# Batch 0's attention inputs prepared on the engines: selection matmuls in place of DMA copies, and a layer norm in batch order

## The chip, the cores and the metric

The kernel runs on one core of one Trainium2 chip. The metric is the device time of one execution in microseconds (us); the times below are medians of timed runs. The core has five engines with queues of their own: TensorE (PE, matrix products; PEld is its weight load), VectorE (DVE), ScalarE (ACT), GpSimd (POOL) and SyncE (SP, which here only issues DMA transfers). They wait for each other through semaphores. Matrix products go to PSUM, eight banks of 128 partitions by 512 f32 values; all else works on SBUF.

## What is computed

A hybrid block on `x` of shape (4, 512, 128), in three layers with residuals:

```
x = x + linear_attention_block(layernorm(x))     # rms norm, causal conv, decay scan, gates, feed-forward
x = x + moe(layernorm(x))                        # 8 experts, the best 2 chosen by token 0 of each batch
x = x + relative_attention(layernorm(x))         # 16 heads of 8, 512 x 512 scores, relative keys and values
x = x + moe(layernorm(x))                        # the same experts once more
```

The part that matters here is the third line. Its scores are

```
s[l, m] = (q[l] . k[m] + q[l] . rel_k[clip(m - l)]) / sqrt(8)
```

for each of 16 heads, with a softmax over `m`, and a second relative table in the values.

## The kernel before

All activations lie transposed, 128 features on the partitions and 4 batches of 512 tokens along the row: `X` is the running sum, `XN` the normalised copy. `experts` and `layer_norm` run over four batches, operation by operation: four matmuls that average over the features, four subtractions on DVE, four squares on ACT, four more averaging matmuls, four logarithms and four exponents on ACT (the inverse root), four scalings on DVE. `bank(half, b)` names PSUM bank `4 * half + b`.

The third layer works through `STEPS` = 64 steps, 16 in a batch, each of 32 query positions with all 16 heads in four rows of scores. A step (`scores`, line 478) multiplies the head-masked queries `QKD` with the keys (`KF`, and `KC` with the last relative key added, for keys far away) and then, on the same banks, the position-masked queries `QR` with the relative keys `RK` (line 513, called the position matmuls in this document). DVE takes the maximum of each row, ACT exponentiates, GpSimd normalises (line 363), TensorE transposes (line 528) and multiplies with the values.

`QR` needs each head's eight query features copied to eight places of partitions, one for each of eight neighbouring positions, and masked by `own_pos` so that a partition keeps only its own position. In the kernel before the copies go through memory for every batch: SyncE writes `QB` (Q with its bias, line 239) to `q_all`, waits for that, and issues 16 transfers (two for each of `MASKS` = 8 copies, line 248) that read a head's rows eight times over. For batch 0 they land in `PROB`, which is free before the loop; DVE masks four of them (line 996), GpSimd the other four (`place`, line 353). For batches 1 to 3 they land in `XN[:, 0, :]` while the loop runs on the batch before, and GpSimd masks them one in a step.

Ahead of the loop, in program order: `experts(0, 1)`; the layer norm of all four batches (`layer_norm(2, 0)`); on TensorE a wait for tables and for a memset of bank 6 (line 918); the projections of batch 0 (`project_piece`); on DVE `keep_piece` (bias added, out of PSUM) and `finish_piece` (`QKD`, `KC`, `VC` from `QB`, `KF`, `VP`). Nothing schedules this: each engine runs its instructions in the order of the code.

Of the kernel before, what the change touches and what calls it, by code (L numbers as in the profile page):

```python
# [96 lines left out]
def hybrid_block(nc, x_in, weights_in, decay_in, bq_in, bk_in, bv_in, wo_in, relk_in, relv_in, out):  # L97
    ctx = ExitStack()
    with ctx:
# [82 lines left out]
        def seen(ap, dims, offset=0):  # L182
# [9 lines left out]
          proj q_out qs_first qs_second qs_in pieces qr_dve qr proj_out tables ov_zero scores max prob inv norm tr pt_act pt_dve or_ orm ov acc ovs y2 xo wo_zero wo_in stored""".split()  # L192
# [4 lines left out]
        block = ctx.enter_context(nc.Block())  # L197

# [14 lines left out]
        def _(sp):  # L213
# [19 lines left out]
            for b in range(NB):  # L233
                sp.wait_ge(S["proj_out"], len(PIECES) * b + 1)
                if b:
                    sp.wait_ge(S["qs_first"], 16 * MASKS)
                    sp.wait_ge(S["qs_second"], 16 * MASKS)
                    sp.wait_ge(S["qs_in"], 2 * 16 * MASKS * (b - 1)) if b > 1 else None
                sp.dma_start(q_all, QB[:, :]).then_inc(S["q_out"], 16)
                sp.wait_ge(S["q_out"], 16 * (b + 1))  # L240
                for m in range(MASKS):
                    k, i = m // HPR, m % HPR
                    if b:
                        sp.wait_ge(S["qr"], HPR + MASKS * (b - 1) + m)
                    to = XN[:, 0, :] if b else PROB[:, k, i, :]
                    for u in range(2):
                        head = HPR * (2 * k + u) + i
                        sp.dma_start(to[PAIR * u:PAIR * (u + 1), :],
                                     bass.AP(tensor=q_all.tensor, offset=head * HD * SEQ, ap=[[0, GQ], [SEQ, HD], [1, SEQ]]))\
                            .then_inc(S["qs_in" if b else "qs_second" if k else "qs_first"], 16)  # L250
# [8 lines left out]
        def _(pool):  # L259
# [83 lines left out]
            residual(0, "x1", 0)  # L343
            residual(1, "xn", 0)

            def place(b, k, i):

                if b == 0:
                    pool.wait_ge(S["qs_second"], 16 * MASKS)
                else:  # L350
                    pool.wait_ge(S["qs_in"], 2 * 16 * (MASKS * (b - 1) + HPR * k + i + 1))
                src = PROB[:, k, i, :] if b == 0 else XN[:, 0, :]
                pool.tensor_tensor(QR[:, b % 2, k, :, i, :], src.rearrange("p (t q) -> p t q", q=GQ),  # L353
                                   seen(own_pos[:, :], [[0, SEQ // GQ], [1, GQ]]), ALU.mult).then_inc(S["qr"], 1)

            pool.wait_ge(S["tables"], TABLES)
            for i in range(HPR):
                place(0, 1, i)
# [12 lines left out]
        def _(pe):  # L371
# [28 lines left out]
            def experts(n, half):  # L400
# [17 lines left out]
                for b in range(NB):  # L418
                    pe.wait_ge(S["map"], NB * n + b + 1)
                    pe.matmul(bank(half, b), expert_map[:, b, :], XN[:, b, :], start=True, stop=True).then_inc(S["y_mm"], 1)  # L420

# [31 lines left out]
            experts(0, 1)  # L453
            layer_norm(2, 0)


# [21 lines left out]
            def scores(n):  # L478
# [9 lines left out]
                if i == 0:  # L488
                    pe.wait_ge(S["pieces"], (b + 1) * len(PIECES))
# [15 lines left out]
                if i == 0:  # L505
                    pe.wait_ge(S["qr_dve"], HPR)
                    pe.wait_ge(S["qr"], HPR + MASKS * b)
# [86 lines left out]
            for to, kind in zip((0, 1, 7), PIECES):  # L594
                project_piece(0, kind, to)
# [36 lines left out]
        def _(act):  # L632
# [96 lines left out]
            layer_norm(2, 0)  # L729
# [36 lines left out]
        def _(dve):  # L766
# [94 lines left out]
            def gates(n, half):  # L861
# [40 lines left out]
                combine(of(X), of(X), lambda b: bank(half, b), ALU.add, "moe", ("pre", NB * (n + 1)), ("y_mm", NB * n))  # L902
# [12 lines left out]
            layer_norm(2, 0)  # L915


            dve.memset(ps[:, 6, :], 0.0).then_inc(S["ov_zero"], 1)

            def keep_piece(b, kind, src, done):  # L920
# [6 lines left out]
                elif kind == "q":  # L927
                    if b:
                        dve.wait_ge(S["q_out"], 16 * b)
# [133 lines left out]
```

## Time and profile before

| what | value |
| --- | --- |
| median of 3 timed runs | 700.3 us (697.37 to 702.49) |
| profiled execution | 704.61 us |
| its span, first to last instruction | 702.9 us |
| mean granted TensorE clock | 0.938 |
| busy: PE, DVE, ACT, POOL | 584.4, 460.4, 351.6, 364.4 us |

The profile is that of one execution. The chain of waits is followed back from the last instruction: at each step to what released it, or to the instruction ahead of it on its engine. A granted clock of 1.00 is 2.4 GHz, 0.50 is 1.2 GHz. The attention loop fills the span from 198 us to about 668 us.

### The profile page before, as it was taken

To read this page: it belongs to the slowest core of one execution; us is meant where nothing else is said; L and a number is where in the kernel's file an instruction comes from. 1 tells how busy PE (TensorE), PEld (TensorE's weight loads), DVE (VectorE), ACT (ScalarE), POOL (GpSimd) and SP (SyncE) were. 2 spreads that over 40 slices of the span, in tenths; PEclk is the share of its full clock that TensorE was granted. 3 is DMA by queue.
4 is the path that set the end of the run, shared out by engine and by line. 5 is a ranking of instruction groups with operands and counts; after the bars stand their busy time and mean duration, and the time that the engine had idled before them with its cause. 6 is when DMAs were issued, how large, how long until landed. Compare 5 with 4: busy or idle time off the path is not lost.

```text
span 702.9 us, 22652 instructions
## 1 busy us (share of the span) xinstructions
PE 584.4 (83%) x9932; PEld 361.7 (51%) x9932; DVE 460.4 (65%) x1009; ACT 351.6 (50%) x802; POOL 364.4 (52%) x356
## 2 busy tenths in 40 slices
PE   3623969757168999999999999999999999999746
PEld 1201424343045665667666567666566676656615
DVE  1699853455347876676867657787767777766363
ACT  1952573404036555465665556656546566545240
POOL 4591450020066668565676765667756566555130
PEclk9976999969569999999999999999999999999986
DMA  6032000000400011100101100001110000000001
GB/s 170 0 60 122 1 4 0 0 1 15 119 1 17 18 48 32 33 3 4 33 19 46 32 19 3 7 29 35 45 33 3 4 3 3 4 2 3 3 1 60
DMA packets 7506, 18.17 MB, mean 26 GB/s; under 512 B 1146, under 2 KB 1208, under 8 KB 7152
## 3 DMA queue, kind: packets, MB, share of 16 engines
q1 hardware_dynamic: 6960, 16.54, 7.6%
q8 instruction: 79, 1.29, 0.8%
q0 software_dynamic: 448, 0.17, 0.6%
q14 instruction: 19, 0.16, 0.1%
HBM read 14.58 MB, written 2.16 MB: 24 GB/s over the span
## 4 chain that ended last, share of the span: by engine, by line
PE 75%; DVE 13%; ACT 4%; issue 3%; DMA 3%; SPq 1%; POOL 1%; DVEq 0%; POOLq 0%
PE ps L528 17%; PE ps L513 13%; PE ps L484 10%; PE ps L569 9%; PE ps L552 7%; PE ps L383 2%; PE ps L578 2%; PE ps L585 2%; PE ps L386 2%; PE ps L415 2%; DVE XN L776 2%; PE ps L445 2%; PE ps L450 1%; PE ps L446 1%; DVE QVK L788 1%
## 5 line engine op out<-in xcount | busy, mean ns | idle before, releaser
L363 POOL TENSOR_TENSOR PROB<-PROB,inv_sum 128x512 f32<-128x512 f32 x256 | 262.0, 1040 | 164.5 <-DVE inv_sum L964 164.5
L734 ACT ACTIVATE PROB<-ps,neg_max 128x512 f32<-128x512 f32 x256 | 174.4, 684 | 115.0 <-DVE neg_max L960 115.0
L960 DVE TENSOR_REDUCE neg_max<-ps 128x1 f32<-128x512 f32 x256 | 172.7, 678 | 14.6 <-PE ps L513 13.2
L970 DVE COPY PT<-ps 128x512 f32<-128x512 f32 x128 | 88.5, 691 | 91.0 <-PE ps L528 89.0
L528 PE MATMUL ps<-ident,PROB 128*128 128x128 f32 x1024 | 140.8, 280 | 3.8 <-DVE PT L970 1.7
L528 PEld LDWEIGHTS ps<-ident,PROB 128*128 128x128 f32 x1024 | 111.4, 141 | 57.3 <-POOL PROB L363 31.0
L741 ACT ACTIVATE PT<-ps 128x512 f32<-128x512 f32 x128 | 76.0, 594 | 106.0 <-PE ps L528 104.9
L513 PE MATMUL ps<-RK,QR 64*32 64x512 f32 (+11 forms) x2048 | 99.6, 491 | 16.5 <-POOL QR L353 16.5
L513 PEld LDWEIGHTS ps<-RK,QR 64*32 64x32 f32 x2048 | 32.0, 107 | 74.5 <-issue 70.6
L552 PE MATMUL ps<-PT,RV 128*32 128x64 f32 x3328 | 54.9, 220 | 7.8 <-issue 5.2
L964 DVE RECIPROCAL inv_sum<-row_sum 128x1 f32<-128x1 f32 x256 | 40.2, 157 | 29.3 <-ACT PROB L734 29.3
L569 PE MATMUL ps<-PT,VP 128*8 128x128 f32 x1664 | 57.2, 273 | 1.0 <-issue 1.0
L484 PE MATMUL ps<-KF,QKD 32*128 32x512 f32 (+11 forms) x512 | 57.0, 506 | 0.0
L552 PEld LDWEIGHTS ps<-PT,RV 128*32 128x32 f32 x3328 | 49.0, 110 | 14.5 <-issue 14.5
L341 POOL TENSOR_TENSOR X<-X,XN 128x512 f32<-128x512 f32 x12 | 17.3, 1472 | 64.5 <-DVE XN L776 64.5
L734 ACT ACTIVATION_READ_ACCUMULATOR PROB<-ps,neg_max 128x1 f32 x256 | 50.3, 197 | 0.0
L978 DVE TENSOR_TENSOR ORM<-ps,own_rel 128x256 f32<-128x256 f32 x128 | 45.4, 416 | 7.1 <-PE ps L552 7.1
L569 PEld LDWEIGHTS ps<-PT,VP 128*8 128x8 f32 x1664 | 39.3, 89 | 11.2 <-issue 11.2
L484 PE MATMUL ps<-KC,QKD 32*128 32x352 f32 (+10 forms) x352 | 30.5, 397 | 7.4 <-ACT PT L741 4.1
L353 POOL TENSOR_TENSOR QR<-XN,own_pos 128x512 f32<-128x512 f32 x24 | 30.8, 1283 | 0.0
L353 POOL TENSOR_TENSOR QR<-PROB,own_pos 128x512 f32<-128x512 f32 x4 | 4.9, 1262 | 47.8 <-DMA PROB<-q_all 47.8
L484 PEld LDWEIGHTS ps<-KF,QKD 32*128 32x128 f32 x512 | 23.6, 189 | 8.5 <-ACT PT L741 3.4
(163 smaller groups left out, 608.3 us busy)
## 6 DMA issues: line engine op xcount, KB each, us to landing
XN<-q_all SPq DMA_DIRECT2D x48, 128.0 KB
RV<-relv_all SPq DMA_DIRECT2D x1, 2560.0 KB, 13.1
PROB<-q_all SPq DMA_DIRECT2D x16, 128.0 KB
WL<-weights_in SPq DMA_DIRECT2D x1, 1060.0 KB, 10.5
X<-x_in SPq DMA_DIRECT2D x4, 256.0 KB, 4.2
q_all<-QB SPq DMA_DIRECT2D x4, 256.0 KB, 2.2
out<-X SPq DMA_DIRECT2D x4, 256.0 KB, 2.5
W<-weights_in SPq DMA_DIRECT2D x1, 708.5 KB, 13.3
```

The costliest lines, as they stand in the source:

```text
L363: pool.tensor_tensor(prob, prob, inv_sum[:, n % 2, r:r + 1].to_broadcast([P, SEQ]), ALU.mult).then_inc(S["norm"], 1)
L484: pe.matmul(ps[:, bank_of(n, r), at:to], QKD[rows, b % 2, STEP // GQ * i:STEP // GQ * (i + 1), :, :].rearrange("p t h q -> p (t h q)"), ke ...
L513: m = pe.matmul(ps[QUAD * g:QUAD * (g + 1), bank_of(n, r), 0:far], QR[rows, b % 2, r // 2, STEP // GQ * i + g, :, :].rearrange("p h q -> p ...
L528: m = pe.transpose(ps[:, to, c * P:(c + 1) * P], PROB[:, t % 2, r, c * P:(c + 1) * P], ident[:, :])
L552: m = pe.matmul(ps[QUAD * j:QUAD * (j + 1), 7, at:at + RGROUP], RV[:, y0 * HD:(y0 + RQ) * HD], seen(PT[:, h % SLOTS, c, 0, 0:1], [[2 * P, ...
L569: m = pe.matmul(ps[QUAD * j:QUAD * j + HD, 6, r * BLOCK:(r + 1) * BLOCK], v[:, par, c, HPR * r + j, :], seen(PT[:, one, c, r, 0:1], [[apar ...
L734: act.activation(PROB[:, n % 2, r, :], ps[:, bank_of(n, r), :], ACT.Exp, bias=neg_max[:, n % 2, r:r + 1], accum_out=row_sum[:, n % 2, r:r ...
L741: act.activation(PT[:, t // 2 % SLOTS, :, r, P * (t % 2):P * (t % 2 + 1)], ps[:, 2 * PAIRS[n % 3][2] + r % 2, :].rearrange("p (c q) -> p c ...
L960: dve.tensor_reduce(neg_max[:, n % 2, r:r + 1], ps[:, bank_of(n, r), :], AX_X, ALU.max, negate=True).then_inc(S["max"], 1)
L964: dve.reciprocal(inv_sum[:, n % 2, r:r + 1], row_sum[:, n % 2, r:r + 1]).then_inc(S["inv"], 1)
L970: dve.tensor_copy(PT[:, t // 2 % SLOTS, :, r, P * (t % 2):P * (t % 2 + 1)], ps[:, 2 * PAIRS[n % 3][2] + r % 2, :].rearrange("p (c q) -> p ...
L978: dve.tensor_tensor(seen(ORM[:, 0, 0:1], [[RQ * P // QUAD, HALF // STEP * 2], [BLOCK, NH], [1, RQ]], offset=RQ * j + HALF * (h % 2)), ps[: ...
```

## The change

For batch 0 alone, three things:

- Q's copies are made by TensorE. GpSimd writes eight selection tables of 128x128 (`selection(m)`, in a part of `PT` that is free before the loop) as copies of columns of the identity; `select(m)` multiplies table `m` with `QB` into PSUM, and DVE masks the result into `QR` (`mask(m)`). SyncE's transfers start with batch 1.
- The layer norm is taken apart (`mean`, `variance`, `square`, `root`, `weighted`, `centred`, `scaled`), so that batch 0 is scaled first, its three projections follow, and the rest of batches 1 to 3 stands between the projections and the selections.
- `QKD`, `KC` and `VC` of batch 0 are made by GpSimd instead of DVE, the memset of bank 6 moves behind the masks, and the first step's key matmuls now wait for the masks as well.

```diff
@@ SyncE
-            for b in range(NB):
+            for b in range(1, NB):
                 sp.wait_ge(S["proj_out"], len(PIECES) * b + 1)
...
@@ GpSimd
             residual(0, "x1", 0)
+            for m in range(MASKS):
+                pool.tensor_copy(selection(m), seen(ident[:, :], [[QUAD, 2], [0, GQ], [1, HD]], offset=PAIR * (m // HPR) + HD * (m % HPR)))\
+                    .then_inc(S["select"], 1)
+
             residual(1, "xn", 0)
...
             pool.wait_ge(S["tables"], TABLES)
+            pool.wait_ge(S["proj_out"], 1)
             for i in range(HPR):
-                place(0, 1, i)
+                m = pool.tensor_scalar(QKD[:, 0, :, i, :], QB[:, :].rearrange("p (t q) -> p t q", q=GQ), own_head[:, i:i + 1], None, ALU.mult)
+            m.then_inc(S["finished"], 1)
+            pool.wait_ge(S["proj_out"], 2)
+            pool.tensor_scalar(KC[:, 0, :], KF[:, 0, :], relk_last[:, 0:1], None, ALU.add).then_inc(S["finished"], 1)
+            pool.wait_ge(S["proj_out"], 3)
+            pool.tensor_tensor(VC[:, 0, :, :, :], VP[:, 0, :, :, :], seen(relv_last[:, :], [[0, NCHUNK], [0, NH], [1, HD]]),
+                               ALU.add).then_inc(S["finished"], 1)
@@ TensorE
-            experts(0, 1)
-            layer_norm(2, 0)
-
+            experts(0, 1, lambda b: mean(0) if b == 1 else mean(1) if b == 3 else None)
+            variance(0)
+            mean(2)
+            mean(3)
+            variance(1)
...
                 if i == 0:
-                    pe.wait_ge(S["pieces"], (b + 1) * len(PIECES))
+                    if b:
+                        pe.wait_ge(S["pieces"], b * len(PIECES))
+                    else:
+                        pe.wait_ge(S["finished"], len(PIECES))
+                        pe.wait_ge(S["qr_dve"], MASKS)
...
+            def select(m):
+
+                if m == 0:
+                    pe.wait_ge(S["select"], MASKS)
+                    pe.wait_ge(S["dev"], 3 * NB)
+                    pe.wait_ge(S["proj_out"], 1)
+                elif m < NROW:
+                    pe.wait_ge(S["proj_out"], m)
+                else:
+                    pe.wait_ge(S["qr_dve"], m - NROW + 1)
+                pe.matmul(ps[:, (m + NROW - 1) % NROW, :], selection(m), QB[:, :], start=True, stop=True).then_inc(S["copied"], 1)
+
+            pe.wait_ge(S["xn"], NB + 1)
+            pe.wait_ge(S["dev"], 2 * NB + 3)
+            for to, kind in enumerate(PIECES):
+                project_piece(0, kind, to)
+            select(0)
+            variance(2)
+            select(1)
+            variance(3)
+            for m in range(2, MASKS):
+                select(m)
             pe.wait_ge(S["rv_in"], 16)
             pe.wait_ge(S["rk_in"], 16 * 2)
-            pe.wait_ge(S["tables"], TABLES)
             pe.wait_ge(S["ov_zero"], 1)
...
@@ ScalarE
-            layer_norm(2, 0)
...
+            square(0)
+            square(1)
+            root(0)
+            square(2)
+            square(3)
+            root(1)
+            root(2)
+            root(3)
@@ VectorE
-            layer_norm(2, 0)
-
-
-            dve.memset(ps[:, 6, :], 0.0).then_inc(S["ov_zero"], 1)
...
+            weighted(0)
+            weighted(1)
+            centred(0)
+            weighted(2)
+            weighted(3)
+            centred(1)
+            centred(2)
+            centred(3)
+            scaled(0)
...
-            for k, (src, kind) in enumerate(zip((0, 1, 7), PIECES)):
-                keep_piece(0, kind, src, k)
+            def mask(m):
+                dve.wait_ge(S["copied"], m + 1)
+                dve.tensor_tensor(QR[:, 0, m // HPR, :, m % HPR, :], ps[:, (m + NROW - 1) % NROW, :].rearrange("p (t q) -> p t q", q=GQ),
+                                  seen(own_pos[:, :], [[0, SEQ // GQ], [1, GQ]]), ALU.mult).then_inc(S["qr_dve"], 1)
+
             for k, kind in enumerate(PIECES):
-                finish_piece(0, kind, k)
-            dve.wait_ge(S["qs_first"], 16 * MASKS)
-            for i in range(HPR):
-                dve.tensor_tensor(QR[:, 0, 0, :, i, :], PROB[:, 0, i, :].rearrange("p (t q) -> p t q", q=GQ),
-                                  seen(own_pos[:, :], [[0, SEQ // GQ], [1, GQ]]), ALU.mult).then_inc(S["qr_dve"], 1)
+                keep_piece(0, kind, k, k)
+                if k == 0:
+                    scaled(1)
+            dve.wait_ge(S["relk_out"], 16)
+            mask(0)
+            scaled(2)
+            mask(1)
+            scaled(3)
+            for m in range(2, MASKS):
+                mask(m)
+            dve.wait_ge(S["lnv"], 2 * NB + 3)
+            dve.memset(ps[:, 6, :], 0.0).then_inc(S["ov_zero"], 1)
```

TensorE's order from the expert outputs (`XN,expert_map`) to the first step's key matmuls (`KC,QKD`), before; `X,averager` are means, `SQ,averager` variances, `XN,W` and `W,XN` the projections:

```order
L420 MATMUL ps<-XN,expert_map 128x512 [waits s_map] x4
L383 MATMUL ps<-X,averager 128x512 [waits s_moe] x4
L386 MATMUL ps<-SQ,averager 128x512 [waits s_sq] x4
L463 MATMUL ps<-XN,W 128x512 [waits s_ov_zero,s_tables,s_wo_in,s_rk_in,s_rv_in]
L463 MATMUL ps<-XN,W 128x512
L461 MATMUL ps<-W,XN 128x128 x4
L484 MATMUL ps<-KC,QKD 128x352 [waits s_pieces]
```

Means and variances now stand between the expert outputs, two variances move behind the projections, and the eight selections (`QB,PT`) are new. The same place on TensorE after the change, from the last two expert outputs on:

```order
L428 MATMUL ps<-XN,expert_map 128x512 [waits s_map] x2
L466 MATMUL ps<-X,averager 128x512 [waits s_moe]
L470 MATMUL ps<-SQ,averager 128x512 [waits s_sq]
L466 MATMUL ps<-X,averager 128x512 [waits s_moe] x2
L470 MATMUL ps<-SQ,averager 128x512 [waits s_sq]
L484 MATMUL ps<-XN,W 128x512 [waits s_dev,s_xn]
L484 MATMUL ps<-XN,W 128x512
L482 MATMUL ps<-W,XN 128x128 x4
L623 MATMUL ps<-QB,PT 128x512 [waits s_proj_out,s_dev,s_select]
L470 MATMUL ps<-SQ,averager 128x512 [waits s_sq]
L623 MATMUL ps<-QB,PT 128x512 [waits s_proj_out]
L470 MATMUL ps<-SQ,averager 128x512 [waits s_sq]
```

Behind it come the other six selections and then the key matmuls, which wait for `s_finished`, `s_qr_dve` and `s_ov_zero`. DVE from the first scaling on (`XN,T` is a scaling, `ps,own_pos` a mask) after the change:

```order
L989 TENSOR_TENSOR XN<-XN,T 128x512 [waits s_rstd]
L1012 TENSOR_SCALAR QB<-ps,bias_q 128x512 [waits s_proj]
L989 TENSOR_TENSOR XN<-XN,T 128x512 [waits s_rstd]
L1008 TENSOR_SCALAR KF<-ps,bias_k 128x512 [waits s_proj]
L1014 TENSOR_TENSOR VP<-ps,bv_row 128x512 [waits s_proj]
L1074 TENSOR_TENSOR QR<-ps,own_pos 128x64x8 [waits s_copied,s_relk_out]
L989 TENSOR_TENSOR XN<-XN,T 128x512 [waits s_rstd]
L1074 TENSOR_TENSOR QR<-ps,own_pos 128x64x8 [waits s_copied]
L989 TENSOR_TENSOR XN<-XN,T 128x512 [waits s_rstd]
L1074 TENSOR_TENSOR QR<-ps,own_pos 128x64x8 [waits s_copied] x6
L1089 MEMSET ps 128x512 [waits s_lnv]
L1042 TENSOR_REDUCE neg_max<-ps 128x1 [waits s_scores] x2
```

Before, the four scalings stood together, with the memset right behind them and the masks at the end. GpSimd's rows ahead of the loop after the change, from the first residual on:

```order
L342 TENSOR_TENSOR X<-X,XN 128x512 [waits s_x1] x4
L346 COPY PT<-ident 128x128 x8
L342 TENSOR_TENSOR X<-X,XN 128x512 [waits s_xn] x4
L360 TENSOR_SCALAR QKD<-QB,own_head 128x64x8 [waits s_proj_out,s_tables]
L360 TENSOR_SCALAR QKD<-QB,own_head 128x64x8 x3
L363 TENSOR_SCALAR KC<-KF,relk_last 128x512 [waits s_proj_out]
L365 TENSOR_TENSOR VC<-VP,relv_last 128x512 [waits s_proj_out]
```

The eight copies and the last four of these rows are new; four masks from `PROB` are gone.

## Rows read from the trace of the kernel before

**Rows 1.** Chain of waits in time order, 156 to 198 us: start, us, what.
```profile
156.61 3.44 PE ps L420 x8
160.05 3.43 PE ps L383 x8
...
166.95 0.69 ACT T L645
167.64 0.53 ACT T L651
168.19 2.50 DVE XN L776 x4
...
170.79 0.50 DVE ps L918
...
171.53 1.46 PE ps L463 x2
...
173.80 2.01 DMA q_all<-QB
175.83 0.59 SPq L248
...
184.39 0.57 SPq L248
...
185.00 7.77 DMA PROB<-q_all
...
192.91 4.93 POOL QR L353 x4
...
197.97 1.32 PE ps L513 x32
```

**Rows 2.** Busy time by stage: from:to, length, busy us (instructions) of each engine.
```profile
core 0: us, PE busy (x) PEld busy (x) DVE busy (x) ACT busy (x) POOL busy (x), PEclk, DMA share, GB/s
...
156.60:171.50 14.90, 10.31 (x25) 4.22 (x23) 8.48 (x13) 7.40 (x13) 0.00 (x0) 1.00 0.00 0
...
180.00:198.00 18.00, 1.53 (x20) 0.75 (x14) 2.50 (x4) 0.00 (x0) 4.92 (x4) 0.50 0.35 93
198.00:205.00 7.00, 7.00 (x83) 4.20 (x84) 3.73 (x9) 2.89 (x8) 4.03 (x4) 0.50 0.01 2
```

**Rows 3.** Chain of waits over the span: a DVE row recurring once a batch.
```profile
228.29 1.32 DVE ORM L978 x4
...
343.38 1.42 DVE ORM L978 x4
...
458.17 1.48 DVE ORM L978 x4
```

**Rows 4.** Timeline of DVE, keeping V out of PSUM: start, us, instruction, [idle before].
```profile
176.10 0.69 DVE L932 TENSOR_TENSOR VP<-ps,bv_row 128x512 f32<-128x512 f32 x1 [0.61 <-PE ps L461]
```

**Rows 5.** Timeline: GpSimd's two residuals, and DVE's scalings beside the second.
```profile
93.19 4.93 POOL L341 TENSOR_TENSOR X<-X,XN 128x512 f32<-128x512 f32 x4
...
138.15 4.63 DVE L776 TENSOR_TENSOR XN<-XN,T 128x512 f32<-128x512 f32 x4 [3.62 <-ACT T L651]
138.92 6.19 POOL L341 TENSOR_TENSOR X<-X,XN 128x512 f32<-128x512 f32 x4 [40.81 <-DVE XN L776]
```

**Rows 6.** Groups of GpSimd by shape: count | busy us, mean ns | idle before.
```profile
L363 POOL TENSOR_TENSOR PROB<-PROB,inv_sum 128x512 f32<-128x512 f32 x256 | 262.0, 1040 | 164.5 <-DVE inv_sum L964 164.5
...
L312 POOL TENSOR_SCALAR gated_B<-H,WL 128x512 f32<-128x512 f32 x6 | 10.8, 1803 | 0.0
```

**Rows 7.** Timeline of TensorE at the start of the loop, 198 to 211 us.
```profile
201.02 0.69 PE L484 MATMUL ps<-KF,QKD 32*128 32x192 f32 x2
...
204.48 2.53 PE L528 MATMUL ps<-ident,PROB 128*128 128x128 f32 x12
...
209.11 0.77 PE L484 MATMUL ps<-KC,QKD 32*128 32x288 f32 x8 [1.18 <-ACT PT L741]
...
210.18 0.99 PE L513 MATMUL ps<-RK,QR 64*32 64x224 f32 x32
```

More of the change, by code:

```diff
@@ L191, in hybrid_block @@
           lg_mm lg top g_e top_2 rows g_mm cols gated map_mm map y_mm moe
-          proj q_out qs_first qs_second qs_in pieces qr_dve qr proj_out tables ov_zero scores max prob inv norm tr pt_act pt_dve or_ orm ov acc ovs y2 xo wo_zero wo_in stored""".split()
+          proj q_out qs_in select copied finished pieces qr_dve qr proj_out tables ov_zero scores max prob inv norm tr pt_act pt_dve or_ orm ov acc ovs y2 xo wo_zero wo_in stored""".split()
         S = {n: sem("s_" + n) for n in names}
@@ L197, in hybrid_block, with selection @@
         block = ctx.enter_context(nc.Block())
+        def selection(m):
+            return seen(PT[:, 2, 0, 0, 0:1], [[1, P]], offset=P * m)
         def bank(half, b):
@@ L398, in project, with experts @@
                     pe.matmul(bank(half, b), weight, moving(b), start=True, stop=True).then_inc(S[done], 1)
-            def experts(n, half):
+            def experts(n, half, between=None):
                 pe.wait_ge(S["xn"], NB * (1 + 2 * n))
@@ L420, in experts @@
                     pe.matmul(bank(half, b), expert_map[:, b, :], XN[:, b, :], start=True, stop=True).then_inc(S["y_mm"], 1)
+                    if between:
+                        between(b)
             layer_norm(0, 0)
@@ L452, in _, with mean, variance @@
             layer_norm(1, 1)
-            experts(0, 1)
-            layer_norm(2, 0)
+            def mean(b):
+                pe.wait_ge(S["moe"], b + 1)
+                pe.matmul(bank(0, b), averager[:, :], X[:, b, :], start=True, stop=True).then_inc(S["mean"], 1)
+            def variance(b):
+                pe.wait_ge(S["sq"], 2 * NB + b + 1)
+                pe.matmul(bank(1, b), averager[:, :], SQ[:, b, :], start=True, stop=True).then_inc(S["var"], 1)
+            experts(0, 1, lambda b: mean(0) if b == 1 else mean(1) if b == 3 else None)
[3 more added lines that the diff above has]
+            variance(1)
             def project_piece(b, kind, to):
@@ L728, in _, with square, root @@
             gates(0)
-            layer_norm(2, 0)
+            def square(b):
+                act.wait_ge(S["dev"], 2 * NB + b + 1)
+                act.activation(SQ[:, b, :], XN[:, b, :], ACT.Square).then_inc(S["sq"], 1)
+            def root(b):
+                act.wait_ge(S["var"], 2 * NB + b + 1)
+                act.activation(T1[:, b, :], bank(1, b), ACT.Ln, bias=ln_eps[:, 0:1]).then_inc(S["lnv"], 1)
+                act.wait_ge(S["lnv"], 2 * NB + b + 1)
+                act.activation(T1[:, b, :], T1[:, b, :], ACT.Exp, scale=-0.5).then_inc(S["rstd"], 1)
+            square(0)
[6 more added lines that the diff above has]
+            root(3)
             def exponent(n, r):
```

49 lines of the change are left out of this document (25 added, 24 removed).

## The prediction

> **What bounds the kernel now.** I read first the chain of waits in order of time, then the busy time by stage, then the rows of the single instructions. In the chain [rows 1] the stretch from 171.53 to 197.97 us holds almost no arithmetic. At 171.53 TensorE projects batch 0's Q; at 173.80 Q goes to memory (2.01); from 175.83 SyncE's queue issues 16 copies back, 0.57 to 0.59 each with 0.04 between (16 rows, the first and the last are shown); the last transfer runs on for 7.77 after its issue at 185.00; GpSimd masks four copies in 4.93; the first position matmul of the attention loop starts at 197.97. The stages [rows 2] say the same: from 180 to 198 us TensorE is busy 1.53 of 18.00 us and ScalarE not at all. In the next stage, 198 to 205, TensorE is busy all 7.00 us at a granted clock of 0.50, that is at 1.2 GHz instead of 2.4; it had idled just before. So this start-up is bound by DMA, on the path, with nothing beside it.
>
> The loop behind it has 64 steps. Four DVE rows that recur once a batch show its pace: 115.09 us from the first to the second batch and 114.79 to the third [rows 3]. It takes as long wherever it starts, so I take what is saved ahead of it as saved at the end.
>
> **Layer norm of batch 0 ahead of the others.** In the chain [rows 1] the four expert outputs start at 156.61 and take 3.44 (0.86 each, two passes); the four means follow with 3.43, again 0.86 each; the variances run to 166.95, then one Ln (0.69), one Exp (0.53), four scalings (2.50, so 0.62 each) and the memset of bank 6 (0.50). Now batch 0's scaling waits only for its own Exp. The new order puts nine matmuls of 0.86 ahead of the last centring: four outputs, four means and batch 0's variance, 156.61 + 7.74 = 164.35. All four centrings stand ahead of the first scaling on DVE, so this is what counts: 0.69 for the last of them (as any DVE pass that reads PSUM, 0.69 [rows 4]) with 0.1 of handover gives 165.1. Batch 0's variance itself, the seventh of the nine, is done at 162.6; one square of batch 1 (no longer than the Ln) and its own Ln and Exp later it is 164.6, so these are hidden. The scaling (0.62) ends at 165.8, and Q's projection starts at 165.9 instead of 171.53: **5.6 us earlier**. The three other batches' Ln, Exp and scalings don't vanish: they move under the projections and the selections.
>
> **Selection instead of DMA.** Removed from the path are the write of Q (2.01), the 16 issues (175.83 to 185.00, 9.17), the last landing (7.77) and GpSimd's masks (4.93). In their place stand eight 128x512 f32 matmuls on TensorE, each followed by a mask on DVE. TensorE runs three projections, eight selections and two variances in one row: 13 x 0.86 = 11.2 us, so 165.9 to 177.1. Its interruptions are short: the first selection needs Q kept (0.81 from the end of Q's projection to the write that waits for it [rows 1]), which falls under the K and V projections. A selection is a full-width f32 matmul like the expert outputs, so I take their 0.86; at 1.2 GHz it would be 1.72 as the lower level is half the upper. The stage 156.6 to 171.5 shows 1.00 with TensorE busy 10.31 of 14.90 [rows 2], and the new order leaves smaller gaps, so I take 1.00.
>
> A mask reads PSUM and writes Q's layout. The nearest row is the V piece, 0.69 for a tensor-by-tensor pass out of PSUM [rows 4]; two bounds are 0.62, the pass of SBUF alone, and 1.16, that pass while GpSimd works (below). On DVE the chain ends so: the last batch's variance is done at 171.9, its Ln and Exp at 173.25, its scaling at 173.9, six masks of 0.69 later it is 178.1 (the last also waits for the matmul at 177.1), and the memset of bank 6, which TensorE now awaits here, 0.50: **178.7**.
>
> **What GpSimd takes over.** The eight 128x128 selection tables are made after the first residual, which ends at 98.1 [rows 5]; even at the 1.80 of a 128x512 scalar pass [rows 6] they take 14.4 and end at 112.5, under the idle time up to the second residual at 138.92. That is their cover; without it they would cost up to 14.4. The finishing pieces are four head masks and KC (scalar passes) and VC (a tensor pass). They start when Q is kept, 167.6. The trace has no such pass with GpSimd alone. Bounds: from below the 1.04 of the normalisation, from above the 1.80 mean of the scalar passes [rows 6]; VC between 1.23, the mask pass of [rows 1], and 1.55, the residual beside a busy DVE [rows 5]. Together 6.4 to 10.6, so ready between 174.0 and 178.2. I take 1.7 and 1.4 (the scalar passes are the same instruction, the normalisation isn't): 9.9, ready at 177.5, under DVE's 178.7 by 1.2 us. The Trainium skill (GPSIMD Engine Reference, 3.1 Elementwise — side-by-side cycle accounting) gives 1.8 cycles for an element of a tight one-input loop, 769 ns for 512 elements; by it GpSimd would be ready near 172.6, and the sum would stay DVE's 178.7. The rows at 1.80 are far above it, and the measurement decides.
>
> DVE and GpSimd slow each other: four scalings on DVE took 4.63 beside GpSimd's residual, 1.16 each, where the four of [rows 1] took 2.50 alone; the residual took 6.19 against 4.93 [rows 5]. The scalings of batches 1 to 3 now meet the finishing pieces. Two of them lie ahead of masks on DVE; 0.54 more for the last, with part of it given back, is why I set the start of the loop's first matmul to **179.0** and not 178.7. The Trainium skill (SBUF — State Buffer, SBUF: two separate sides) holds that a VectorE pass with two SBUF inputs and a GpSimd pass that reads SBUF exclude each other for a whole instruction. By it the masks, with one input in PSUM, stay clear and a scaling can lose a full GpSimd pass of 1.7; the start would then be 179.9.
>
> **Start of the loop.** The first step's key matmuls, which lay under the DMA wait, are now on the path: 1.07 in the loop (209.11 to 210.18 [rows 7]). So the position matmuls start at 179.0 + 1.07 = 180.1 instead of 197.97: **17.9 us earlier**. Then the clock. From 198 to 205 us TensorE was busy all 7.00 at 1.2 GHz [rows 2], so at the full clock at most 3.5 would go; but exponents, GpSimd's normalisation and DVE's copies stand between and don't depend on it. What surely stands on the path is TensorE's row from the key matmuls at 201.02 to the first transposes at 204.48, 3.46 [rows 7], half of which is 1.73; some of the transposes before the third step at 209.11 come on top. If the clock is low after all, nothing is gained. Between 0 and 3.5 I take **2.0**, nearest that half. For it TensorE must be at 2.4 GHz there; it works up to 177.1 and then pauses under 2 us.
>
> **Sum.** 17.9 + 2.0 = 19.9 off the profiled run's 704.6 gives 684.7. The median of the three timed runs is 700.3, 4.3 below that profiled run, with a spread from 697.37 to 702.49; the same 19.9 off it gives **680.4**, my forecast. DMA of batches 1 to 3 is untouched: SyncE's queue now begins with batch 1's write, whose issue waits for batch 1's Q as before.
>
> **Rivals.**
> 1. GpSimd becomes what the loop waits for. The head masks write runs of eight elements with gaps; the nearest row with that layout costs no more than 1.23 [rows 1], which speaks against. For it: the margin is only 1.2 us. Each 0.2 more for a scalar pass is 1.0 later. At 2.5 each, 5 x 2.5 + 1.7 = 14.2, ready at 181.8: 2.8 later, 683.2; at 3.5, 688.
> 2. TensorE stays at 1.2 GHz through projections and selections. For it: the clock was low after the idle spell at 198 [rows 2]. Against: here work precedes. The 13 matmuls would cost 11.2 more and the 2.0 be lost: 680.4 + 13.2 = 693.6.
> 3. No change: the copies' DMA hid something else that holds the loop until 198. Everything else that the loop waits for was loaded long before (the chain shows no other transfer near it [rows 1]), so 700.3 at little chance.
> 4. Slower: the loop, started with other offsets between engines, settles at a longer step. Its place is the 64 steps, its price 64 times the extra. It eats the gain at 19.9 / 64 = 0.31 a step, and at 0.45 a step the time is 700.3 + 8.9 = 709.2. Against: three batches with different entries agree within 0.3 us in 16 steps [rows 3], 0.02 a step.
>
> **Chances and range.** The forecast (gain of 17 to 23) 0.77; rival 1 at 682 to 688 0.15; rival 2 0.04; rival 3 0.02; rival 4 0.02. The time is that of the first. From below, DVE's 178.7 instead of 179.0 and the full 3.5 of the clock give 678.6, and the spread of the runs (2.6 about their middle) makes it 676; from above rival 1 reaches 688. About 1% is what a measurement of this kernel can tell from no change: faster 0.92 (the forecast and rival 1), within it 0.06 (rivals 2 and 3), slower 0.02.
>
> **What would show it.** Right: no DMA out of Q's copy before the loop in the SyncE queue's rows; Q's projection near 166; eight selections at 0.86; the first position matmul near 180; a granted clock near 1.00 there. The finishing passes of GpSimd show their real price: if the key matmuls wait for VC, rival 1 holds. The forecast is wrong if the loop's 16 steps no longer take some 115 us, or if the clock in the selections is 0.50.

## The result, and the profile after

| | before | after |
| --- | --- | --- |
| median of timed runs | 700.88 us (697.37 to 702.49) | 678.91 us (677.18 to 682.11) |
| profiled execution, its span | 704.61, 702.9 us | 682.11, 680.2 us |
| mean granted TensorE clock | 0.938 | 0.954 |
| busy PE, DVE, ACT, POOL | 584.4, 460.4, 351.6, 364.4 us | 588.6, 460.3, 351.8, 372.5 us |

Ratio after to before: 0.970, 95% interval 0.964 to 0.975. The four engines are busy as long as before or a little longer; what is gone is time in which they waited.

The chain of waits of the changed kernel, from the expert outputs (L428) to the first maxima of the loop, answers to [rows 1]. L466 are means, L470 variances, L484 and L482 projections, L623 selections, L505 key matmuls, L537 position matmuls:

```profile
154.87 1.72 PE ps L428 x4
...
162.89 0.69 DVE XN L985
163.58 0.61 DVE XN L989
...
164.24 1.98 PE ps L484 x4
166.22 0.89 PE ps L482 x8
167.11 0.86 PE ps L623 x2
167.97 0.86 PE ps L470 x2
...
170.55 5.16 PE ps L623 x12
...
175.74 0.69 DVE QR L1074
...
176.53 0.50 DVE ps L1089
...
177.22 1.15 PE ps L505 x16
178.37 0.45 PE ps L537 x16
```

No DMA and no SyncE row is left in it. From Q's projection (164.24) to the last selection (175.71) TensorE runs one row without a gap; then the last mask (L1074), the memset (L1089) and the first key matmul follow each other. From the start of the expert outputs to the first position matmul it is 23.5 us here, and it was 41.4 in [rows 1].

The busy time by stage, for the expert outputs and the layer norm, for projections and selections, and for the first steps of the loop (the line of [rows 2] gives the columns):

```profile
154.80:165.00 10.20, 9.68 (x23) 3.92 (x22) 6.10 (x9) 4.62 (x9) 0.00 (x0) 1.00 0.00 0
165.00:177.00 12.00, 10.70 (x31) 4.88 (x29) 9.44 (x15) 3.11 (x5) 9.27 (x6) 1.00 0.00 0
177.00:187.00 10.00, 7.67 (x116) 5.01 (x120) 6.44 (x17) 5.53 (x15) 5.07 (x5) 1.00 0.01 2
```

Where TensorE was busy 1.53 of 18 us before, four engines now share the work of 12 us, and the loop starts at a granted clock of 1.00 (2.4 GHz) instead of 0.50 [rows 2].

GpSimd's timeline: the tables behind its first residual, then what it took over from DVE.

```profile
95.98 3.84 POOL L346 COPY PT<-ident 128x128 f32<-128x128 f32 x8
136.91 6.20 POOL L342 TENSOR_TENSOR X<-X,XN 128x512 f32<-128x512 f32 x4 [37.08 <-DVE XN L837]
166.33 6.48 POOL L360 TENSOR_SCALAR QKD<-QB,own_head 128x512 f32<-128x512 f32 x4 [23.22 <-DVE QB L1012]
172.79 1.57 POOL L363 TENSOR_SCALAR KC<-KF,relk_last 128x512 f32<-128x512 f32 x1
174.34 1.26 POOL L365 TENSOR_TENSOR VC<-VP,relv_last 128x512 f32<-128x512 f32 x1
```

A table takes 0.48, all of it in time that GpSimd had idle up to 136.91. The finishing passes are done at 175.60, 1.6 us before the key matmuls start.

DVE's timeline beside them, two scalings (L989) and the last six masks:

```profile
170.25 0.69 DVE L989 TENSOR_TENSOR XN<-XN,T 128x512 f32<-128x512 f32 x1 [1.48 <-ACT T L781]
171.97 0.69 DVE L989 TENSOR_TENSOR XN<-XN,T 128x512 f32<-128x512 f32 x1 [0.42 <-ACT T L781]
172.57 3.85 DVE L1074 TENSOR_TENSOR QR<-ps,own_pos 128x512 f32<-128x512 f32 x6
```

And the loop's pace, the DVE row of [rows 3] in the chain after:

```profile
205.90 1.32 DVE ORM L1060 x4
...
321.46 1.42 DVE ORM L1060 x4
...
437.67 1.42 DVE ORM L1060 x4
```

115.56 and 116.21 us a batch, against 115.09 and 114.79 before.

**Where the 22.7 us between the two spans went.** Two profiled executions differ by chance too, so I measure from the start of the expert outputs, which the change doesn't touch (156.45 before, 154.71 after by TensorE's timeline). The 1.74 us ahead of it go back to X, whose last piece lands earlier after the change. No line of the change touches that transfer, but whether the 1.74 come by chance or with the new program is open: the piece lands at 11.6 and 12.0 us in the profiles of the two kernels with the old start (before, e5_before_warm) and at 7.7 to 9.4 in the ten others. In the table, "3rd step" is that step's first key matmul, and "rest" goes from there to the end. The experiments of the next section stand in it too; what they say "by the marks" is read from it.

| us | outputs to Q's projection | to first position matmul | from there to 3rd step | rest |
| --- | --- | --- | --- | --- |
| before | 15.08 | 41.52 | 11.14 | 493.79 |
| after | 9.53 | 23.59 | 8.41 | 493.49 |
| layer norm alone | 9.53 | 35.50 | 10.86 | 490.72 |
| selection alone | 14.89 | 28.25 | 8.41 | 493.46 |
| extra head masks | 9.53 | 29.33 | 11.17 | 489.55 |
| finishing on DVE | 9.53 | 23.74 | 8.41 | 491.27 |
| before, kept warm | 15.09 | 42.12 | 8.40 | 486.49 |
| reordered | 8.98 | 21.45 | 8.40 | 492.44 |
| reordered, kept warm | 8.98 | 21.45 | 8.40 | 484.09 |

So the change gave 5.55 us up to Q's projection, 12.38 more up to the position matmuls, and 2.73 in the first two steps: 20.7 us.

### The profile page after: what moved, and what is told of

Same layout as the page of the kernel before. It is cut to its first block, busy times and chain, and to the rows that moved or that the text cites. A ratio compares the mean times of both kernels' runs of the same rounds, so it can differ in the third digit from the quotient of the medians.

```text
span 680.2 us, 22670 instructions
## 1 busy us (share of the span) xinstructions
PE 588.6 (87%) x9948; PEld 362.8 (53%) x9948; DVE 460.3 (68%) x1007; ACT 351.8 (52%) x802; POOL 372.5 (55%) x366
## 4 chain that ended last, share of the span: by engine, by line
PE 80%; DVE 12%; ACT 4%; issue 3%; DMA 1%; SPq 0%; DVEq 0%
PE ps L552 17%; PE ps L537 13%; PE ps L505 10%; PE ps L593 9%; PE ps L576 7%; PE ps L406 2%; PE ps L602 2%; PE ps L609 2%; PE ps L391 2%; PE ps L423 2%; PE ps L455 2%; PE ps L394 2%; PE ps L460 2%; PE ps L456 2%; DVE QVK L849 1%
## 5 line engine op out<-in xcount | busy, mean ns | idle before, releaser
L537 PE MATMUL ps<-RK,QR 64*32 64x512 f32 (+11 forms) x2048 | 97.5, 485 | 0.0
L537 PEld LDWEIGHTS ps<-RK,QR 64*32 64x32 f32 x2048 | 31.3, 106 | 56.6 <-issue 53.0
L505 PE MATMUL ps<-KF,QKD 32*128 32x512 f32 (+11 forms) x512 | 56.2, 500 | 0.4 <-issue 0.4
L505 PE MATMUL ps<-KC,QKD 32*128 32x352 f32 (+10 forms) x352 | 29.0, 380 | 6.2 <-ACT PT L802 4.1
L505 PEld LDWEIGHTS ps<-KF,QKD 32*128 32x128 f32 x512 | 22.9, 185 | 8.7 <-issue 3.4
L505 PEld LDWEIGHTS ps<-KC,QKD 32*128 32x128 f32 x352 | 14.5, 182 | 22.6 <-ACT PT L802 12.1
```

The costliest lines, as they stand in the source:

```text
L505: pe.matmul(ps[:, bank_of(n, r), at:to], QKD[rows, b % 2, STEP // GQ * i:STEP // GQ * (i + 1), :, :].rearrange("p t h q -> p (t h q)"), ke ...
L537: m = pe.matmul(ps[QUAD * g:QUAD * (g + 1), bank_of(n, r), 0:far], QR[rows, b % 2, r // 2, STEP // GQ * i + g, :, :].rearrange("p h q -> p ...
```

## The experiments

**Layer norm alone** (e1_norm_only). The changed order of the layer norm and GpSimd's finishing pieces stay; Q's copies go through DMA as before, masked half by DVE and half by GpSimd:

```diff
-            for b in range(1, NB):
+            for b in range(NB):
...
-                        sp.dma_start(XN[PAIR * u:PAIR * (u + 1), 0, :],
+                        sp.dma_start(to[PAIR * u:PAIR * (u + 1), :],
...
+            for i in range(HPR):
+                place(0, 1, i)
```

> Theory A: the gain is the sum of two parts ahead of the loop, 5.6 us from batch 0's layer norm coming first and 12.2 us from selections in place of DMA, and of 2.7 us from the TensorE clock at the loop's start. This kernel keeps the batch order of the layer norm and GpSimd's finishing pieces, and goes back to DMA for Q's copies. Expected: from the expert outputs to Q's projection 9.4 us (14.9 before), from there to the first position matmul 25 to 26 us (26.4 before), a granted clock near 0.5 at the loop's start as before; so 6 us less than the kernel before, about 695. Rival B: the layer norm's order is hidden behind something else, and all of the gain is the DMA's: then 700 to 701.

694.09 us, ratio 0.991 (0.988 to 0.994). By the marks 6.3 us: 6.02 up to the position matmuls and 0.28 behind. The layer norm's order pays by itself, since the whole chain of DMA hangs on Q.

**Selection alone** (e2_select_only). The layer norm of before, then projections, selections, masks and GpSimd's finishing:

```diff
-            experts(0, 1, lambda b: mean(0) if b == 1 else mean(1) if b == 3 else None)
-            variance(0)
...
+            experts(0, 1)
+            layer_norm(2, 0)
```

> The other half: the layer norm of all four batches as before, then selections on TensorE, GpSimd making the finishing pieces, the memset of bank 6 in its old place. Theory A: Q's projection 14.9 us after the expert outputs as before, then TensorE's row of three projections and eight selections (9.5 us at 2.4 GHz, up to 3 us more if the clock is still low after TensorE's pause for the layer norm), mask and key matmuls: first position matmul 26.5 to 29.5 us after the expert outputs (41.4 before). With the clock's 2.7 us that is 14.5 to 17.5 us less than before, 683.5 to 686.5. GpSimd's pieces end 26.5 us after the expert outputs and may bind by a microsecond. Rival B (all of the gain is the DMA's): 679, as the whole change.

683.94 us, ratio 0.977 (0.971 to 0.983); by the marks 16.0. With the 6.3 of the other part that makes 22.3 where both together give 20.7: the parts are not quite independent. From Q's projection to the position matmuls this kernel is 0.70 shorter than the whole change, which has the memset on the path there; what e1_norm_only gains behind Q's projection (0.47, and 0.28 in the first steps) makes most of the remaining 0.9. The two variances that stand between selections in the whole change (2 x 0.86 = 1.72) do not show in the sum: without them TensorE's row from Q's projection to the last selection takes 11.42 us here, against 11.47. Behind the 4.42 us pause of the old layer norm the three projections run at a low clock and take 4.54 us, where they take 2.87 in the whole change (the line of [rows 2] gives the columns, the clock is 0.62):

```profile
167.57:172.11 4.54, 4.54 (x13) 2.87 (x14) 1.50 (x2) 0.00 (x0) 2.25 (x2) 0.62 0.00 0
```

So the new order of the layer norm, which leaves a pause of 0.52 there, also spares the projections the low clock.

**GpSimd's slack** (e3_pool_twice). Four more head masks ahead of KC, written to a buffer that is overwritten later:

```diff
+                pool.tensor_scalar(QKD[:, 1, :, i, :], QB[:, :].rearrange("p (t q) -> p t q", q=GQ), own_head[:, i:i + 1], None, ALU.mult)
```

> The changed kernel with GpSimd's four head masks made twice (once into a buffer of the next batch that is overwritten later), 6.5 us more on GpSimd. In the profile of the changed kernel GpSimd is ready at 175.60 and the key matmuls start at 177.22, so theory A gives GpSimd 1.6 us of slack: the loop starts 4.9 us later, 683.8. If GpSimd were what the loop waits for already: 6.5 us later, 685.4. If its pieces are hidden by something longer: 679. The DVE scalings beside GpSimd's passes stay at 0.69 if scalar passes on GpSimd don't slow them, as in the changed kernel.

688.87 us, ratio 0.983 (0.978 to 0.989). TensorE's timeline of this kernel around the start of the loop:

```profile
180.16 1.56 PE L507 MATMUL ps<-KC,QKD 32*128 32x352 f32 x8 [6.32 <-POOL VC L367]
...
182.18 1.32 PE L539 MATMUL ps<-RK,QR 64*32 64x160 f32 x32
...
188.70 3.87 PE L554 MATMUL ps<-ident,PROB 128*128 128x128 f32 x16
```

The key matmuls start 27.31 us behind the expert outputs instead of 22.51: 4.80 later. That is the 6.18 added, less the slack of 1.6, plus 0.25 of handover from the last GpSimd pass. The time rose by more, 10.0 us by the medians. After 6.32 us of idling TensorE runs the first steps at half speed again: the 32 position matmuls take 1.32 as in [rows 1] (0.77 after), and the two first steps 11.17 instead of 8.41. A late GpSimd costs its delay and here the clock too: together 8.5 us by the marks up to the third step. The rest is 3.9 us shorter in this profile, nearly all of it in steps that hold one of the pauses of the last section.

**Finishing on DVE** (e4_finish_dve). GpSimd's three pieces go back to DVE, behind `keep_piece`:

```diff
+            for k, kind in enumerate(PIECES):
+                finish_piece(0, kind, k)
...
-            pool.tensor_scalar(KC[:, 0, :], KF[:, 0, :], relk_last[:, 0:1], None, ALU.add).then_inc(S["finished"], 1)
```

> The changed kernel with the finishing pieces back on DVE, ahead of its masks: four passes of 0.42, one of 0.48 and one of 0.68, 2.8 us on DVE, nothing on GpSimd. DVE waits 1.48 us ahead of the scaling of batch 2 and some 0.4 more, so theory A (TensorE's row of 13 matmuls sets the start, DVE is nearly as late) gives 1 to 1.5 us later, about 680. If DVE's passes come on the path in full: 2.8 later, 681.7. If DVE had that slack all along: 679.

679.24 us, ratio 0.970 (0.964 to 0.976), the same as after; the position matmuls start 0.15 later. This part of the change did nothing for the time: DVE had room for the pieces while TensorE worked through its row. They used that room up: in the chain of this kernel the start hangs on DVE, which runs from 168.7 us to the last mask without a pause.

**Before, kept warm** (e5_before_warm). The kernel of before, with 16 matmuls (`WARM`) that nobody reads under the wait for the copies:

```diff
+                if n == 0:
+                    for _ in range(WARM):
+                        pe.matmul(ps[:, 5, :], averager[:, :], KF[:, 0, :], start=True, stop=True)
```

> The kernel before with 16 matmuls of 128x512 f32 added on TensorE, whose result nobody reads, into a free PSUM bank while the copies of Q are on their way; nothing else changes. Theory A holds that 2.7 us of the gain come from the TensorE clock at the loop's start (first position matmul to the third step's key matmuls 11.1 us before, 8.4 after). The 16 take 14 to 17 us of a wait of 16.5; then the clock is 1.00 at the loop's start and that stretch takes 8.4: 2.7 us less than before, about 698. Rival C: the stretch is shorter for another reason (what the other engines still have to do), then the time is that of before, 701, or more where the added matmuls run into the loop.

694.26 us, ratio 0.993 (0.990 to 0.996). TensorE's timeline:

```profile
184.13 16.07 PE L508 MATMUL ps<-KF,averager 128*128 128x512 f32 x32
200.81 0.78 PE L517 MATMUL ps<-RK,QR 64*32 64x160 f32 x32 [0.61 <-POOL QR L354]
```

The position matmuls take 0.78 instead of 1.32 and the first two steps 8.40 instead of 11.14: 2.74, the clock term by itself, with nothing else of the change. The time fell by more, and the table shows where: the rest of the kernel is 7.3 us shorter in the profile. This kernel has fewer of the pauses that the last section is on. Compared step by step, 7.2 of the 7.3 lie in the seven steps in which one of the two kernels has a pause, six in the kernel before and one here. The pauses themselves sum to 3.4 us less; a step with a pause lost 0.2 to 1.1 us beyond the pause.

**Reordered** (e6_best). The last two variances move behind the selections, two scalings and the memset into the loop:

```diff
-            select(0)
+            for m in range(MASKS):
+                select(m)
             variance(2)
-            select(1)
             variance(3)
-            for m in range(2, MASKS):
-                select(m)
```

> The changed kernel taken further along theory A, by which TensorE's row sets the start: the variances of batches 2 and 3 move behind the eight selections, their scalings into the loop's steps 1 and 2 (the roots in a buffer of their own), the memset of bank 6 into step 0, and batch 0 is scaled ahead of the last centring. Expected against the changed kernel: Q's projection 0.6 us earlier, TensorE's row 1.7 us shorter with the two variances under the last mask, the memset's 0.6 gone: key matmuls 20.3 us after the expert outputs instead of 22.35, 2 us less in all, about 677. If DVE or GpSimd set the start (GpSimd's pieces end about 20.1 us after the expert outputs): 0 to 1 us less. If the scalings in the loop cost steps: no gain or up to 1.4 us lost.

677.75 us, ratio 0.968 (0.964 to 0.971). The position matmuls start 2.14 us earlier than after. Q's projection gives 0.55 of it, since one centring more stands behind the first scaling. Nearly all of the rest is the last mask, the memset and their handovers (1.51). TensorE's row is no shorter, 11.43 us: the two variances (L474) still stand ahead of the key matmuls (L509), but the last mask now runs under them, and the memset is in the loop.

```profile
173.44 1.72 PE ps L474 x4
175.15 1.08 PE ps L509 x16
...
186.40 1.05 DVE XN L992
```

The loop gives back most of it. The third and fourth steps take 6.04 and 7.44 us instead of 5.77 and 5.87, 1.83 more in all. A scaling stands on the chain of waits (L992 above), and in the fourth step the granted clock falls to 0.58 (190.6 to 194.1 us), where the changed kernel has 1.00; why is not shown. The next kernel has the same scalings, a clock of 1.00 there and a fourth step of 6.04, so 1.4 of the 1.83 is the clock. What is left of the 2.14 is 0.3, and the timed runs of 678.91 and 677.75 overlap: no gain is shown for the time.

**Reordered, kept warm** (e7_best_warm). Idle-time matmuls in the other stretches with a low clock: around the first means, ahead of the output gate, around the gate logits of both expert layers:

```diff
+            def warm(count, to):
+                for _ in range(count):
+                    pe.matmul(ps[:, to, :], averager[:, :], seen(averager[:, :], [[0, SEQ // D], [1, D]]), start=True, stop=True)
...
+                warm(6, 0 if n else 7)
...
+                warm(4, 7)
...
+            warm(5, 7)
...
+            warm(4, 0)
...
+            warm(5, 0)
```

> The kernel of e6_best with 128x512 matmuls that nobody reads where TensorE idles ahead of stretches with a low granted clock: 5 ahead of and 4 behind the means of the first layer norm, 5 ahead of the output gate, 6 ahead of and 4 behind the gate logits of both expert layers. Its outputs are the same. Theory A, those stretches are bound by TensorE's clock, as the loop's start was: the first means and the first projections run at 0.86 for two passes instead of up to 1.65 (their eight and sixteen passes save some 2 to 3 us each), the stretch from 140 to 155 us (granted clock 0.55 in e6_best) saves 2 to 2.5, its twin behind the loop as much; about 667 to 671 us. Theory B, these stretches are bound by DVE, ScalarE and GpSimd, which do not run on that clock, and the added matmuls stand in the way of real ones here and there: 674 to 679 us.

666.15 us, ratio 0.952 (0.949 to 0.956): some 12 us better than after or the reordered kernel, and the fastest here. The last expert layer, first in the timeline of the reordered kernel, then of this one (gate columns, gate product):

```profile
660.40 1.86 PE L420 MATMUL ps<-ident,gate_rows 4*128 4x4 f32 x8 [4.81 <-DVE gate_rows L958]
663.26 6.57 PE L427 MATMUL ps<-gated_B,W 128*128 128x128 f32 x32 [0.99 <-DVE gated_B L963]
```

```profile
650.09 1.05 PE L426 MATMUL ps<-ident,gate_rows 4*128 4x4 f32 x8 [1.19 <-DVE gate_rows L969]
652.13 3.84 PE L433 MATMUL ps<-gated_B,W 128*128 128x128 f32 x32 [0.99 <-DVE gated_B L974]
```

Up to the expert outputs it gains 5.55 us (the first means take 3.70 instead of 6.60, the projections behind them 7.11 instead of 9.55), from the last layer norm to the end 3.5, and 4.8 between. Of these 1.4 are the fourth step with its clock, and 2.8 lie in steps with a pause in either kernel, so they are not all the added matmuls' doing. Not every place paid: in the middle expert layer the same product still took 6.59 (6.16 without the added matmuls), and the next eight passes of the first projections 6.16 (3.67 without).

The last two experiments, on the pauses, stand in the last section.

## Why the prediction was right, and where it was not

**What bounds the kernel.** Right. The wait for Q's copies was on the path and hid nothing but the first key matmuls; either part alone moved the end.

**Layer norm of batch 0 ahead.** 5.6 forecast, 5.55 measured: nine matmuls, then one centring (0.69), one scaling (0.61) and Q's projection, as the chain shows.

**Selection instead of DMA.** The sum of both steps, 17.9, was 17.93. But two terms under it were wrong and cancelled, so that the match to a few hundredths is luck. The prediction let DVE's chain end last, at 178.7. In the trace TensorE's row does, narrowly: it ran 11.47 us (11.2 forecast), the last mask waits for it, and mask, memset and handovers of 0.1 and 0.2 take 1.51. DVE had only 0.09 us to wait for the last selection. And the 0.3 us for DVE's scalings slowed by GpSimd were not there: the last two took 0.69 each beside GpSimd's scalar passes, as the first did alone (0.68), not the 1.16 of [rows 5].

**What GpSimd takes over.** Passes of 1.62 (head masks, the mean of one of 1.86 and three of 1.55), 1.57 and 1.26 us, where 1.7 and 1.4 were taken; ready 1.6 us early, where 1.2 was forecast. The Trainium skill's 769 ns for 512 elements (GPSIMD Engine Reference, 3.1 Elementwise — side-by-side cycle accounting) does not agree with these rows: the passes take twice as long. The rule that a VectorE pass with two SBUF inputs and a GpSimd pass that reads SBUF exclude each other (the Trainium skill, SBUF — State Buffer, SBUF: two separate sides) is not borne out by the last two scalings: no full pass of 1.6 was lost. It may fit the first head mask, which began while batch 1's scaling ran and took 0.31 us more than the next three (in e2_select_only, with no scaling beside it, it took 1.57). Beside the residual, a GpSimd tensor-by-tensor pass, scalings did slow down [rows 5], and so they did beside the normalisation, another such pass, in the loop of the reordered kernel: 1.14 for the scaling, 3.49 instead of 3.04 for three normalisations. What in these passes makes the difference was not tried.

**Start of the loop.** The mechanism was right and the term too small: 2.0 was taken between 0 and 3.5, 2.73 was measured, and 2.74 came out when the clock alone was changed (e5_before_warm). More of the first two steps hangs on TensorE than the one stretch that I halved: the first step's position matmuls alone, ahead of that stretch, gave 0.55 (1.25 to 0.70 up to the next key matmuls).

**Sum.** 20.7 us by the marks for the 19.9 of the prediction. The medians differ by 22.0 with an interval of 17.2 to 25.0 (from the ratio), which holds both.

**Rivals.** GpSimd did not set the start; how close it was, and what it would have cost, e3_pool_twice shows. The price in the prediction was too low there, as it counted the delay without the clock that falls with it. The clock stayed at 1.00. The loop did take 0.47 and 1.42 us longer in two batches, not in every step: single pauses (below), of which the kernel before has as many.

## What to carry to other kernels

Small copies that rearrange data between partitions can go through TensorE as selection matmuls when it idles anyway; here eight of 0.86 us replaced a DMA chain of 24 us. A TensorE idle spell was paid twice in this kernel, as the wait (16.46 us before, 6.32 in e3_pool_twice) and as slow matmuls behind it (2.7 and 2.8 us in the first two steps), so price both, and try matmuls that nobody reads in such spells where the stretch behind them hangs on TensorE; not every place gained by them. When work moves to another engine, check whether the engine that it leaves was on the path at all.

## What was not expected: TensorE waits for its own program

In the loop TensorE sometimes stands still with no wait open. The chain of the changed kernel, and TensorE's timeline at the same place:

```profile
376.68 1.98 PE ps L576 x124
378.67 1.82 issue
380.48 0.31 PE ps L576 x4
```

```profile
376.68 1.98 PE L576 MATMUL ps<-PT,RV 128*32 128x64 f32 x124
380.48 0.31 PE L576 MATMUL ps<-PT,RV 128*32 128x64 f32 x4 [1.82 <-issue]
```

124 of 128 short matmuls run in 1.98 us, then nothing for 1.82. The DMA view of the window from 377 to 381 us has one packet of the instruction queue (packets, MB, share of 16 engines):

```profile
q8 instruction: 1, 0.02, 2.1%
```

There are 79 such packets of 16 KB in the span. I numbered TensorE's records in the trace from 0 (weight loads, matmuls, semaphores). In before, after and e1 to e7 there are 45 pauses of 0.2 us or more without an open wait, 2 to 7 in a kernel. Every one begins at a record whose number leaves 193 when divided by 256, and ends 1.2 to 1.6 us after the end of an instruction packet. Before has 7 of them with 6.2 us together, after 6 with 6.5, e5_before_warm 2 with 2.8, e7_best_warm 3 with 2.1. Each of these kernels has one profile, so how the pauses vary between executions of one kernel is not shown.

In the changed kernel the packet ahead of each of the six pauses begins 0.4 to 2.9 us after TensorE has passed the 193 before, and takes 0.9 to 1.5 us. Four of the six pauses follow the stretches of 256 records that TensorE ran through fastest, in 2.4 to 2.8 us; no stretch without a pause took under 3.4.

Two experiments moved the program. The changed kernel with eight small matmuls that nobody reads at TensorE's start:

```diff
+            pe.wait_ge(S["const_ready"], 1)
+            for _ in range(8):
+                pe.matmul(ps[:, 7, 0:8], averager[:, :], averager[:, 0:8], start=True, stop=True)
```

> The changed kernel with eight matmuls of 128x8, read by nobody, as TensorE's first instructions, while it waits for X: only the place of everything later in TensorE's program moves, by eight matmuls. In the runs so far TensorE stands still for 0.3 to 2 us at some places inside runs of matmuls of the attention loop with no wait left open, and the loop (first to last ORM row) took from 425 to 433 us with it. Theory P, the places depend on where an instruction lies in TensorE's program: the loop's length moves out of the 430 to 432 us of the kernels near this one, or the pauses move to other steps; the time moves with it by up to 6 us from 679. Theory R, they depend on the steps (what the other engines do there): the pauses stay in the steps of the changed kernel, the loop stays at 430 to 432 and the time at 679.

679.03 us, ratio 0.968 (0.964 to 0.972). Its profiled execution took 1471.73 us: matmuls took about twice as long or more at a granted clock of 1.00 throughout, for a reason that stays open. That time is not in the ratio, and its rows can't be set beside the others; a second profile was taken:

> The kernel of e8_pad once more, for a profile with TensorE at its usual speed (in that of e8_pad every matmul took about twice as long through the whole span). Theory P: the pauses begin at 193 of 256 by the count that includes the 16 added instructions, 16 earlier in the work than in the changed kernel. Theory R: behind the same matmuls as in the changed kernel.

678.8 us. An f32 matmul is two matmuls and two weight loads in the records, so the shift is 32, not the 16 that I wrote. Its pauses begin at numbers 3777, 5057 and 19905, all 193 over a multiple of 256, and so 32 records earlier in the work than in the changed kernel. TensorE's timeline, at a new pause and at the place where the changed kernel stood still for 1.82:

```profile
260.63 1.98 PE L579 MATMUL ps<-PT,RV 128*32 128x64 f32 x124
264.90 0.31 PE L579 MATMUL ps<-PT,RV 128*32 128x64 f32 x4 [2.29 <-issue]
...
378.97 1.99 PE L579 MATMUL ps<-PT,RV 128*32 128x64 f32 x128
```

The old pause is gone, all 128 run through, and a new one of 2.29 stands in another step, where the changed kernel has none. The work of the other engines is the same in both; only the place in TensorE's program differs.

The other experiment has 64 such matmuls:

```diff
-            for _ in range(8):
+            for _ in range(64):
```

> The changed kernel with 64 matmuls of 128x8 (and their 64 weight loads), read by nobody, as TensorE's first instructions under the wait for X: 128 instructions more in its program, and no work that anything waits for. In the nine profiles so far every one of the 45 pauses of TensorE in the loop of 0.2 us or more without an open wait has begun at an instruction of TensorE's rows, counted from the start, whose number leaves 193 when divided by 256, and ended 1.2 to 1.6 us after a 16 KB packet of the instruction queue. Theory P: TensorE waits there for its own program. Then all pauses stand at 193 again by the new count, which is half a block away in the work: not behind the same matmuls as in the changed kernel. Shifted by half a block, the boundaries fall more often into dense rows of short matmuls; worked out from the changed kernel's own rows, the pauses sum to 7 to 12 us instead of 6.5: about 680 to 685 us. Theory R: the pauses come from what the other engines do in those steps and the 193 is chance: same matmuls as in the changed kernel, 6.5 us, 679.

699.68 us, ratio 1.000 (0.997 to 1.003), which neither theory gave. 64 f32 matmuls are 256 records and not 128, so the blocks lie in the work as in the changed kernel, shifted by exactly one: four of its five pauses stand behind the same matmuls, and the run tells nothing apart. And they are not hidden under the wait for X, as TensorE's timeline shows:

```profile
1.05 27.48 PE L435 MATMUL ps<-averager 128*128 128x8 f32 x128 [1.05 <-POOL rms_eps L263]
28.38 2.05 PE L391 MATMUL ps<-X,averager 128*128 128x512 f32 x2
```

0.21 us a record for eight columns. The first mean starts at 28.38 instead of 7.72, 20.7 us late, and that is the whole of the time lost.

So TensorE waits at these places for the next 256 instructions of its program. The Trainium skill (Runtime: NRT & Kernel Launch, Instruction fetch mechanics) has the program come in blocks of 16 KiB, 256 instructions, fetched while the block before runs, with a cost that is mostly hidden. The trace agrees on the size and on "mostly": of 79 blocks two to seven cost something, 0.2 to 2.3 us each, mostly where short matmuls run through a block faster than the next one arrives. How many depends on where the block ends fall, so any edit that adds or removes instructions on TensorE can move the time by a few us that have nothing to do with its purpose. In this change the 20.7 us lie ahead of the first pause, and the sums behind are nearly equal (6.2 and 6.5), so they are its own; of what e5_before_warm gains by the marks, most is not.
